# Graph attention softmax passes: VectorE's order of work, and two gathers by one product per tile

**Trace summary.** One profiled execution on the slowest core, in us unless ns is written; L12 is line 12 of the kernel. 1 busy time (PEld: TensorE's weight loads), 2 busy tenths in 40 slices (PEclk: granted clock), 3 DMA queues, 4 the chain that ended last, 5 costly groups with the idle time before them and its releaser, 6 DMA issues. The chain is left out here.

```text
span 8048.2 us, 125410 instructions
## 1 busy us (share of the span) xinstructions
PE 4749.8 (59%) x34986; PEld 3955.9 (49%) x34987; DVE 3852.4 (48%) x11738; ACT 1873.3 (23%) x4889; POOL 5544.2 (69%) x5840
## 2 busy tenths in 40 slices
PE   2555554333356565557777767777666666566665
PEld 2455443333344444435555545555455555466665
DVE  5444432222232111147777757777566666444444
ACT  2333331111112222222222232222222222111111
POOL 3777766777747777737777557777377777277776
PEclk7766775656557777767878877888755555666666
DMA  4666652222223333335555455555344444254443
GB/s 127 196 188 198 192 149 78 78 78 78 78 61 94 92 92 92 83 103 166 168 167 168 117 155 166 168 167 167 94 114 116 116 115 113 71 132 131 131 133 100
DMA packets 730163, 1012.26 MB, mean 126 GB/s; under 512 B 358264, under 2 KB 399288, under 8 KB 729752
## 3 DMA queue, kind: packets, MB, share of 16 engines
q1 hardware_dynamic: 516328, 550.62, 23.0%
q0 software_dynamic: 213552, 458.86, 22.1%
HBM read 912.10 MB, written 96.87 MB: 125 GB/s over the span
## 5 line engine op out<-in xcount | busy, mean ns | idle before, releaser
L750 POOL DMA_INDIRECT gat_rows<-xw_table,gat_index x2496 | 2359.6, 945 | 1078.5 <-issue 722.9
L1982 PE MATMUL bank<-gat_msg_s,gat_hot 128*128 128x264 f32 (+1 forms) x4992 | 1606.0, 483 | 186.9 <-DVE acc L1904 132.5
L1982 PEld LDWEIGHTS bank<-gat_msg_s,gat_hot 128*128 128x128 f32 x4992 | 1160.1, 273 | 461.7 <-DVE acc L1904 205.3
L799 PE MATMUL bank<-gcn_msg_s,gcn_hot 128*128 128x128 f32 x3328 | 649.3, 376 | 682.3 <-DVE acc L809 659.0
L750 POOL DMA_INDIRECT att_rows<-pre_table,att_index x832 | 785.2, 944 | 377.2 <-issue 243.5
L750 POOL DMA_INDIRECT msg_rows<-pre_table,msg_index x832 | 787.1, 946 | 348.5 <-issue 252.3
L750 POOL DMA_INDIRECT gcn_rows<-in_x,gcn_index x832 | 810.8, 975 | 299.9 <-issue 247.5
L750 POOL DMA_INDIRECT gcn_rows<-x_table,gcn_index x832 | 793.5, 954 | 308.5 <-issue 252.9
L799 PEld LDWEIGHTS bank<-gcn_msg_s,gcn_hot 128*128 128x128 f32 x3328 | 618.5, 286 | 710.6 <-DVE acc L809 572.7
L990 PE MATMUL bank<-gcn_rel,gcn_rhot 100*128 100x128 f32 x1664 | 319.3, 370 | 523.1 <-DVE gcn_rhot L936 523.0
L1883 DVE TENSOR_TENSOR gat_msg_s<-gat_rows,bank 128x2112 f32<-128x2112 f32 (+1 forms) x312 | 623.0, 1997 | 6.8 <-ACT bank L1792 0.6
(11 more groups left out here) (304 smaller groups left out, 8528.2 us busy)
## 6 DMA issues: line engine op xcount, KB each, us to landing
gat_hot_half<-edge_hots SPq DMA_DIRECT2D x312, 256.0 KB
gat_dhot<-dst_hots SPq DMA_DIRECT2D x312, 256.0 KB
gcn_dst<-dst_rows SPq DMA_DIRECT2D x104, 512.0 KB, 7.9
gcn_ids<-rel_rows SPq DMA_DIRECT2D x104, 400.0 KB
gat_rows<-xw_table,gat_index POOLq DMA_INDIRECT x2496
edge_hots<-gcn_hot_half SPq DMA_DIRECT2D x104, 256.0 KB, 2.1
dst_hots<-gcn_dhot SPq DMA_DIRECT2D x104, 256.0 KB, 3.0
next_rows<-gcn_coming SPq DMA_DIRECT2D x104, 256.0 KB
```

The lines of the kernel that those rows point to most:

```text
L750: pool.indirect_dma_start(self.rows[n.q][:, j, :], None, self.table, bass.IndirectOffsetOnAxis(ap=self.index[n.q][:, j:j + 1], axis=0))\
L799: ins = pe.matmul(place(banks, g, width), hot[:, j, :], msg[:, j, 0:width], start=j == tiles[0], stop=j == tiles[-1])
L1982: ins = pe.matmul(bank_of(n, g)[:, 0:wide], hot[n.q][:, j, :], msg[q][:, j, :], start=j == n.groups[g].start, stop=j == n.groups[g].stop - 1)
```

**Starting point.**

| what | value |
|---|---|
| median of 3 runs | 8047.97 us (8041.09 to 8052.16) |
| the profiled execution's own time | 8049.92 us |
| its span | 8048.2 us |
| busy over the span: PE, DVE, ACT, POOL | 59%, 48%, 23%, 69% |
| busy in 3700 to 4200 us, first attention layer: PE, DVE, ACT, POOL | 363.46, 384.98, 120.22, 377.54 us |
| granted TensorE clock in that stretch | 0.80 |
| busy in 6200 to 6700 us, third attention layer: PE, DVE, ACT, POOL | 315.53, 315.25, 121.34, 377.95 us |
| granted TensorE clock in that stretch | 0.54 |

**Task.**

```python
xw = (x @ W).reshape(n_nodes, H, C)
al_s = jnp.einsum('nhc,hc->nh', xw, a_src)
al_d = jnp.einsum('nhc,hc->nh', xw, a_dst)
logits = jax.nn.leaky_relu(al_s[src] + al_d[dst], LRELU_SLOPE)
m = jax.lax.stop_gradient(jax.ops.segment_max(logits, dst, num_segments=n_nodes))
e = jnp.exp(logits - m[dst])
denom = jax.ops.segment_sum(e, dst, num_segments=n_nodes)
alpha = e / denom[dst]
out = jax.ops.segment_sum(alpha[:, :, None] * xw[src], dst, num_segments=n_nodes)
```

**Modification.** On VectorE, `messages` goes from lag 2 to lag 3, and the scaling and adding into the accumulator from lag 3 to lags 4 and 5, at other places in the order; the early part takes two blocks of a broken step. TensorE's `sums` goes from lag 3 to lag 4. ScalarE's widening of the one-hot matrices goes from lag 1 to lag 2. `pick` and `dst_gather` make one product per tile instead of three: the three parts lie side by side in the columns, and VectorE adds them with a `tensor_reduce` each, from PSUM into SBUF (`found`, `drow`). `maxima` loads the block numbers of the three steps before as well. `kept` has four slots instead of two.

```diff
-        ends, ends_rest = (ring_sb(st, s, TWO, [P, BATCH, HEADS + 1]) for s in ("ends_s", "ends_rest"))
-        ends_low = ring_sb(st, "ends_low", TWO, [P, BATCH, HEADS + 1], BF16)
+        cuts = ring_sb(st, "ends_s", TWO, [P, BATCH, PARTS, HEADS + 1])
+        ends, ends_rest, ends_low = ([t[:, :, k, :] for t in cuts] for k in range(PARTS))
+        found, merged = ring_sb(st, "found", TWO, [P, BATCH, HEADS]), st.sem("merged")
...
-        kept = [own_ps[:, q * MOST * HEADS:(q + 1) * MOST * HEADS].rearrange("p (g h) -> p g h", g=MOST) for q in range(TWO)]
+        kept = [own_ps[:, q * MOST * HEADS:(q + 1) * MOST * HEADS].rearrange("p (g h) -> p g h", g=MOST) for q in range(RING)]
...
-        drow = row_ps[:, 0:BATCH * 2 * HEADS].rearrange("p (b h) -> p b h", b=BATCH)
+        drow, joined = ring_sb(st, "drow", TWO, [P, BATCH, 2 * HEADS]), st.sem("joined")
...
+        all_upper = lambda t: t.bitcast(BF16).rearrange("p b k (h two) -> p b (k h) two", two=2)[:, :, :, 1]
...
-                pipeline(act, (0, gather.bring_index(act)), (2, pack), (2, bring), (1, hots.widen(act, summed, BLOCKS_OF)), (3, fading), (3, power))
+                pipeline(act, (0, gather.bring_index(act)), (2, pack), (2, bring), (3, fading), (3, power), (2, hots.widen(act, summed, BLOCKS_OF)))
...
+                    view = pick_ps[:, 0:BATCH * PARTS * (HEADS + 1)].rearrange("p (b k h) -> p b k h", b=BATCH, k=PARTS)
+                    back = 3 if n.turn is not None else min(3, n.total(1, 0))
+                    ids = blocks_of(nc, dve, m, n, back)
...
                     dve.wait_ge(picked, n.total(1, RING + 1))
-                    dve.tensor_scalar(pen[q][:, :].unsqueeze(2), view[:, :, HEADS:HEADS + 1], -1.0, -FAR, ALU.add, ALU.mult)\
+                    dve.tensor_scalar(pen[q][:, :].unsqueeze(2), view[:, :, 0, HEADS:HEADS + 1], -1.0, -FAR, ALU.add, ALU.mult)\
                         .then_inc(penal, 1)
+                    dve.tensor_reduce(found[q][:, :, :], view[:, :, :, 0:HEADS].rearrange("p b k h -> p b h k"), AX.X, ALU.add)\
+                        .then_inc(merged, 1)
+                    dve.wait_ge(merged, n.total(1, 1))
                     dve.wait_ge(penal, n.total(1, 1))
-                    dve.tensor_tensor(cand[q][:, :, :], view[:, :, 0:HEADS], spread(pen[q][:, :], HEADS), ALU.add)\
+                    dve.tensor_tensor(cand[q][:, :, :], found[q][:, :, :], spread(pen[q][:, :], HEADS), ALU.add)\
                         .then_inc(offered, 1)
...
                 def logits(n):
                     q = n.of(TWO)
                     dve.wait_ge(dst_rows, n.total(1, RING + 1))
-                    dve.tensor_tensor(lg[q][:, :, :], al_s[q][:, :, :], drow[:, :, 0:HEADS], ALU.add)\
+                    dve.tensor_reduce(drow[q][:, :, :], row_ps[:, 0:BATCH * PARTS * 2 * HEADS]
+                                      .rearrange("p (b k h) -> p b h k", b=BATCH, k=PARTS), AX.X, ALU.add).then_inc(joined, 1)
+                    dve.wait_ge(joined, n.total(1, 1))
+                    dve.tensor_tensor(lg[q][:, :, :], al_s[q][:, :, :], drow[q][:, :, 0:HEADS], ALU.add)\
                         .then_inc(logit, 1)
                     dve.wait_ge(logit, n.total(1, TWO + 1))
                     dve.scalar_tensor_tensor(lg[q][:, :, :], lg[q][:, :, :], 0.2, lg[q][:, :, :], ALU.mult, ALU.max)\
                         .then_inc(leaky, 1)
                     dve.wait_ge(leaky, n.total(1, 1))
-                    dve.tensor_tensor(lg[q][:, :, :], lg[q][:, :, :], drow[:, :, HEADS:2 * HEADS], ALU.subtract)\
+                    dve.tensor_tensor(lg[q][:, :, :], lg[q][:, :, :], drow[q][:, :, HEADS:2 * HEADS], ALU.subtract)\
                         .then_inc(shifted, 1)
...
-                    dve.tensor_copy(kept[q][:, 0:n.blocks, :], fade[q][:, 0:n.blocks, :]).then_inc(fade_kept, 1)
+                    dve.tensor_copy(kept[n.q][:, 0:n.blocks, :], fade[q][:, 0:n.blocks, :]).then_inc(fade_kept, 1)
...
                 def adds_early(n):
-                    ids = earlier or blocks_of(nc, dve, m, n)
-                    scale(n, 0, ids)
-                    if n.blocks > 1:
-                        add(n, 0, ids)
-
-                def adds_late(n):
-                    ids = earlier or blocks_of(nc, dve, m, n)
+                    ids = known.pop(2, None)
                     if n.blocks == 1:
-                        add(n, 0, ids)
-                    for g in range(1, n.blocks):
+                        return
+                    ids = ids or blocks_of(nc, dve, m, n)
+                    for g in range(TWO):
                         scale(n, g, ids)
                         add(n, g, ids)
-                    earlier.clear()
+
+                def adds_late(n):
+                    ids = known.pop(3, None) or blocks_of(nc, dve, m, n)
+                    for g in range(n.blocks) if n.blocks == 1 else range(TWO, n.blocks):
+                        scale(n, g, ids)
+                        add(n, g, ids)
 
                 dve.sem_inc(scanned, RING)
                 dve.sem_inc(masked, 1)
                 dve.sem_inc(offered, 1)
-                dve.sem_inc(shifted, 1)
                 dve.sem_inc(logit, TWO)
                 dve.sem_inc(local, TWO)
                 dve.sem_inc(msg_made, RING)
                 dve.sem_inc(topped, 1)
                 dve.sem_inc(fade_kept, TWO)
-                pipeline(dve, (1, scan), (2, maxima), (1, run_ends), (1, cut_ends), (2, logits), (2, keep_fade), (3, adds_early),
-                         (2, messages), (3, adds_late))
+                pipeline(dve, (1, scan), (2, maxima), (5, adds_late), (1, run_ends), (1, cut_ends), (3, messages), (4, adds_early),
+                         (2, logits), (2, keep_fade))
...
-                    pe.wait_ge(offered, n.total(1, 1))
-                    pieces = upper(ends[q][:, :, :]), upper(ends_rest[q][:, :, :]), ends_low[q]
+                    wait_past(pe, merged, n.total(1, 0))
+                    size = PARTS * (HEADS + 1)
+                    pieces = all_upper(cuts[q][:, :, :, :])
                     for j in range(BATCH):
-                        for k, piece in enumerate(pieces):
-                            ins = pe.matmul(pick_ps[:, j * (HEADS + 1):(j + 1) * (HEADS + 1)], hots.half[n.q][:, j, :], piece[:, j, :],
-                                            start=k == 0, stop=k == PARTS - 1)
+                        ins = pe.matmul(pick_ps[:, j * size:(j + 1) * size], hots.half[n.q][:, j, :], pieces[:, j, :],
+                                        start=True, stop=True)
                     ins.then_inc(picked, 1)
...
-                    size = 2 * HEADS
+                    size = PARTS * 2 * HEADS
...
-                    pe.wait_ge(shifted, n.total(1, 1))
+                    wait_past(pe, joined, n.total(1, 0))
                     for j in range(BATCH):
-                        for k in range(PARTS):
-                            ins = pe.matmul(row_ps[:, j * size:(j + 1) * size], dhot[n.q][:, j * P:(j + 1) * P],
-                                            parts[q][:, n.group_at[j], k, :], start=k == 0, stop=k == PARTS - 1)
+                        ins = pe.matmul(row_ps[:, j * size:(j + 1) * size], dhot[n.q][:, j * P:(j + 1) * P],
+                                        parts[q][:, n.group_at[j], :, :].rearrange("p k h -> p (k h)"), start=True, stop=True)
                     ins.then_inc(dst_rows, 1)
...
-                pipeline(pe, (1, turn), (3, sums(0)), (1, turn_back), (2, dst_gather), (1, pick), (3, sums(1)))
+                pipeline(pe, (1, turn), (4, sums(0)), (1, turn_back), (2, dst_gather), (1, pick), (4, sums(1)))
```

More of the change, by code:

```diff
@@ L713, in wait_past, with blocks_of @@
         eng.wait_ge(sem, value)
-def blocks_of(nc, eng, m, n, with_last=False):
-    more = BLOCKS_OF[n.r - 1] if with_last else 0
+def blocks_of(nc, eng, m, n, back=0):
+    more = sum(BLOCKS_OF[(n.r - k) % TURN_STEPS] for k in range(1, back + 1))
     groups = ds(n.before(BLOCKS_OF, -more), more + n.blocks)
@@ L1789, in power @@
                     q = n.of(TWO)
-                    act.wait_ge(shifted, n.total(1, 2))
+                    act.wait_ge(shifted, n.total(1, 1))
                     act.wait_ge(msg_made, n.total(1, RING))
@@ L1794, in _ @@
                 hots.start(act)
-                pipeline(act, (0, gather.bring_index(act)), (2, pack), (2, bring), (1, hots.widen(act, summed, BLOCKS_OF)), (3, fading), (3, power))
+                pipeline(act, (0, gather.bring_index(act)), (2, pack), (2, bring), (3, fading), (3, power), (2, hots.widen(act, summed, BLOCKS_OF)))
             @block.vector
             def _(dve):
-                earlier = []
+                known = {}
                 def scan(n):
@@ L1826, in maxima @@
                     q = n.of(TWO)
[L1827 to L1830, removed]
+                    view = pick_ps[:, 0:BATCH * PARTS * (HEADS + 1)].rearrange("p (b k h) -> p b k h", b=BATCH, k=PARTS)
```

(18 more changed lines are left out.)

**Estimate beforehand.** GpSimd's gathers were taken to set 10.0 us a step, with VectorE's need rising to 10.05 us; 208 wide steps times 0.25 us is 52 us, plus 10 us of drains, gave 8110 us, range 8050 to 8190.

**Outcome.** Change in run time: +12.7%.

The changed kernel took 9067.43 us, median of 8 runs (9057.95 to 9074.17), beside 8047.23 us before: 1.1268 times as long (95% interval 1.1255 to 1.128), 1020 us more. Nearly all of it lies in the three attention passes: from their first gather to their last it was 3324.6 us before (3528.6 to 6853.2, so past the 6700 us named above) and is 4336.9 us now (3539.9 to 7876.8), 1012 us more.

The account below looks back on a forecast made before the run.

Parts of the forecast that it names:

- a small excess of VectorE over GpSimd's pace: Wide attention layers: VectorE's need rises from about 9.6 to 10.05 us a step, just over GpSimd's 10 us.
- the ring of gather buffers: The gather four steps on waits for the later 2.35 us product; GpSimd's spare time falls from most of a step to about nothing.
- GpSimd sets the pace at 10.0 us a step: Attention passes: gathers of 1.25 us each make 10.0 us a step, so faster TensorE or VectorE gains almost nothing.
- The two reductions take 0.4 and 0.57 us: VectorE's two added reductions a step, of 192 and 384 inputs, estimated between measured ones of 268 and 686 ns.
- VectorE's waits for sums and destination rows vanish, 0.6 us a step: The change removes VectorE's waits of 14.6 and 14.4 us in 50 steps, or 0.6 us a step.
- VectorE's need becomes 9.6 - 0.6 + 1.05 = 10.05 us: Wide layers, per step: 9.6 us needed before, 0.6 of waits removed, 1.05 for two reductions and two more dependent steps.
- The product a turn later leaves the gathers no slack: 0.25 us a step: Two wide layers: heavy VectorE steps now hold up GpSimd; 10.25 us a step expected, 52 us over 208 steps.
- The narrow layer has room and stays at 10 us: Narrow third layer's attention pass: no slow-down expected, 10 us a step as before.
- Each pass drains longer, 10 us together: Ends of the three attention passes: each drains a few us longer, 10 us together.
- The rival: the broken steps' adds, spread over more turns, no longer reach GpSimd, and the kernel takes 8030 us: VectorE's uneven steps stop reaching GpSimd, reductions fit the slack, few waits vanish: 8030 us; faster by over 0.2% had chance 0.08.

**Why the prediction was wrong.**

The forecast was 8110 us, 62 us over before, and the changed kernel took 9067 us, 1020 over. The main cause: the new order of work, not the new products. With the order alone the kernel took 8792.6 us beside 8070.1, 722 us more; with the products alone 8092.1 beside 8065.5, 27 us more. The new order turns every step of VectorE into one serial chain with hand-overs to ScalarE and TensorE that nothing covers, 13.9 us a step in the wide layers instead of 10.0, and on that chain the new products cost another 298 us, 0.96 us a step beside 0.90 us for the two reductions. That the kernel would be slower was forecast, but from a small excess of VectorE over GpSimd's pace and from the ring of gather buffers. Of that the new products alone gave 27 us; nearly all of the slow-down came from waits that the forecast did not have, so that its direction came true was largely luck.

- *GpSimd sets the pace at 10.0 us a step.* The trace of the kernel before bears it out, with 5.2 us in 500 spent in a wait for another engine. After the change GpSimd is idle 6.3 us a step instead of 2.5, and the copy of gathered rows waits for them in 10 of 312 steps.
- *The two reductions take 0.4 and 0.57 us.* Right: 0.35 and 0.55 us. In the old order the new products with them cost 27 us.
- *VectorE's waits for sums and destination rows vanish, 0.6 us a step.* Right.
- *VectorE's need becomes 9.6 - 0.6 + 1.05 = 10.05 us.* This is the step that failed: in the wide layers a step took 13.9 us. The sum took off the waits that the change removes, and it put the waits that the new order makes at nothing. There are three. First, with the logits last in VectorE's turn, ScalarE's exponential, its widening of the one-hots (1.04 us) and its copy of the source terms, and TensorE's transpose of these come between two turns: the scan, first in the next turn, waits 1.94 us a step for the transpose, and with the copy moved ahead of the exponential, into four buffers, the kernel was 350 us faster. Second, the block numbers of four steps are loaded into registers behind the scan, and VectorE is idle 1.24 us a step there instead of 0.32: the median load went from 0.60 to 1.63 us, and with the loads ahead of the scan the kernel was 344 us faster. Third, VectorE's late adds now come in the middle of a turn, TensorE's sums wait for them, and TensorE's turning back of the maxima stands behind the sums, so that VectorE waits for it 3.4 us in one step of four: with the turning back ahead of them the kernel was 225 us faster.
- *The product a turn later leaves the gathers no slack: 0.25 us a step.* It does not bind in the changed kernel, where gathered rows are nearly always there in time. What the trace suggests is that it binds once the chain is cut: with all three repairs in one kernel it still took 8465.2 us, 395 over before, with GpSimd waiting for the product and ScalarE for the gather by turns. And one more wait in that loop is dear: the kernel with the copy moved ahead took 10023 us where ScalarE brought VectorE's run-end flags a turn behind the copy, and 8740 us where it brought them right behind it.
- *The narrow layer has room and stays at 10 us.* Wrong, 12.4 us a step. The waits do not shrink with the columns: the scan waits for the transpose 71.0 us in 500 there, and 70.0 us in the wide layer. With all three repairs it is 10.8 us a step.
- *Each pass drains longer, 10 us together.* Too small. From the last gather of the first pass to the first of the second it is 103.9 us before and 115.9 after, from the second to the third 101.8 and 111.5, and from the last gather of the third to the kernel's end 1195.0 and 1203.3: some 30 us together.
- *The rival: the broken steps' adds, spread over more turns, no longer reach GpSimd, and the kernel takes 8030 us.* With the new order alone it took 722 us more.

What holds the 395 us that the three repairs leave is not shown.

Could the old profile have told? For the first of the three waits, yes. The diff lists which part follows which on each engine. Between logits and scan VectorE had the product, 2.35 us, and the diff takes it away, while on ScalarE it puts the widening behind the exponential; ScalarE's exponential, widening, indices and copy (0.23, 1.06, 0.19 and 0.25 us each) and TensorE's transpose (0.34 us) were in the old trace, some 2 us together, and that is the size of the new wait. The loads were there as well, up to 1199 ns for the block numbers of two steps.

**What to carry to other kernels.**

When parts of a software pipeline change places, walk one full turn across all engines: for each hand-over, from the instruction that releases the other engine to the one that needs its answer, add up what the other engines do in between, their unrelated work in order included, and compare it with what still stands between the two. What was free because a long instruction covered it becomes a wait when that instruction moves. A buffer ring's slack must be counted again when its reader moves a turn later, and a register load belongs in that sum too, when it stands behind an instruction that waits.

**What the runs showed of the hardware.**

A register load on VectorE's queue is not small: 521 to 1199 ns for two to five block numbers, 1035 to 1647 ns for seven. The number of registers does not settle it alone, since seven took some 1.04 us in some steps and some 1.63 us in most. It starts only once the scan ahead of it has got through its waits: the scan of 3914.62 us had waited 1.95 us, and the load began at 3914.7 us. Placed ahead of those waits, it made the kernel 344 us faster; where the scan has no longer wait left, with all three repairs, the load shows again as 1.70 us of idle time. The Trainium skill, page "Runtime: NRT & Kernel Launch", section "Instruction fetch mechanics", gives about 200 ns a register for such loads, with those ahead of a kernel as its case, which for seven registers makes an estimate of 1.4 us; the trace has a median of 1.63 us for these loads inside the kernel.

TensorE's granted clock in 3700 to 4200 us was 0.67 in the mean instead of 0.80, more of the stretch at 1.2 and less at 2.4 GHz, with TensorE busy 287 us of 500 instead of 363, and a matmul of the sums took 586 ns in the mean instead of 498. The transpose, TensorE's link in the chain to the scan, took 339 ns in the mean instead of 344. No run separates what the lower clock costs from what the new order costs.
